# A fused attention and FFN layer: P times V grouped by two score tiles, and another order of work in the last pair of heads

**Trace summary.** The page is one execution under the profiler, slowest core; times in us unless marked ns, Lnnn a source line. Parts: engine busy times, 40 slices in busy tenths (PEclk is TensorE's granted clock), DMA queues, the critical chain, the costliest instruction groups (busy, mean ns, idle before and its releaser), DMA issues.

```text
span 326.5 us, 4326 instructions; the slowest of 8 cores (322.3 to 326.9 us)
## 1 busy us (share of the span) xinstructions
PE 311.9 (96%) x1581; PEld 230.5 (71%) x1581; DVE 178.1 (55%) x368; ACT 141.1 (43%) x209; POOL 177.9 (54%) x89
## 2 busy tenths in 40 slices
PE   4899999999999999999997999999999999999993
PEld 1688888876565555555665888888888888888882
DVE  0743616788666656662297777465564552322265
ACT  2235621215545545578648564545435444122210
POOL 4616299939999999991045075674665750000000
PEclk9699999999999999999999999999999999999998
DMA  5969999998735670132321042321311000000002
GB/s 66 294 168 210 397 216 222 263 276 295 199 87 113 133 157 18 26 123 83 97 66 65 23 164 73 112 83 64 128 67 64 0 2 0 0 2 1 1 32 96
DMA packets 14829, 36.63 MB, mean 112 GB/s; under 512 B 3844, under 2 KB 4696, under 8 KB 13784
## 3 DMA queue, kind: packets, MB, share of 16 engines
q1 hardware_dynamic: 14808, 36.36, 40.3%
HBM read 26.80 MB, written 5.24 MB: 98 GB/s over the span
## 4 chain that ended last, share of the span: by engine, by line
PE 86%; DVE 7%; DMA 3%; ACT 1%; SPq 1%; issue 1%; DVEq 0%
PE psum L1168 27%; PE psum L1075 11%; PE psum L1193 11%; PE psum L1004 8%; PE psum L971 7%; PE psum L1033 7%; PE psum L1057 6%; PE psum L1030 3%; DMA raw<-in_wqkv 2%; PE psum L1155 2%; PE psum L1061 1%; PE psum L1138 1%; DVE x_own_res_lo L849 1%; PE psum L995 1%; DVE stats L884 1%; DVE wug_mixed L845 1%
## 5 line engine op out<-in xcount | busy, mean ns | idle before, releaser
L1168 PE MATMUL psum<-xt,wug_part 128*128 128x512 f32 x384 | 90.1, 390 | 0.0
L1168 PEld LDWEIGHTS psum<-xt,wug_part 128*128 128x128 f32 x384 | 72.1, 188 | 15.6
L555 POOL TENSOR_TENSOR wug_part<-wug_mixed,wug_part 128x1024 fp32r<-128x1024 f32 x16 | 39.2, 2455 | 45.0 <-ACT wug_part L627 45.0
L634 ACT ACTIVATE probs<-psum 128x1024 f32<-128x1024 f32 (+1 forms) x40 | 37.6, 940 | 34.8 <-PE psum L1061 34.6
L797 DVE CUSTOM_DVE_ANT_0 masked_rows<-psum,row_mask 128x256 f32<-128x256 f32 (+1 forms) x64 | 34.2, 557 | 17.5 <-PE psum L1004 16.3
L1193 PE MATMUL psum<-wd_hi,h_part 128*128 128x512 f32 (+1 forms) x136 | 39.9, 376 | 0.0
L1075 PE MATMUL psum<-probs,v_all 128*33 128x512 f32 (+7 forms) x256 | 38.4, 413 | 0.0
L1004 PE MATMUL psum<-k_stacks,q_stacks 96*128 96x512 f32 (+1 forms) x96 | 36.9, 413 | 0.1
L845 DVE TENSOR_TENSOR wug_mixed<-wug_raw 128x512 f32<-128x512 f32 x32 | 30.6, 999 | 0.3 <-POOL wug_part L555 0.3
L910 DVE SCALAR_TENSOR_TENSOR hidden<-psum,ws_ug,silu 128x512 f32<-128x512 f32 x16 | 12.0, 752 | 34.3 <-PE psum L1168 32.8
L561 POOL TENSOR_TENSOR rot_part<-wd_raw,rot_part 128x512 fp32r<-128x512 f32 x16 | 21.1, 1320 | 15.2 <-ACT rot_part L656 15.2
(11 more groups left out here) (112 smaller groups left out, 423.6 us busy)
## 6 DMA issues: line engine op xcount, KB each, us to landing
wug_raw<-in_wug SPq DMA_DIRECT2D x16, 512.0 KB, 3.4
wd_raw<-in_wd SPq DMA_DIRECT2D x4, 1024.0 KB, 10.9
q_stacks<-q_parts SPq DMA_DIRECT2D x24, 128.0 KB, 3.8
k_stacks<-stage_k SPq DMA_DIRECT2D x24, 128.0 KB, 3.8
k_stacks<-k_parts SPq DMA_DIRECT2D x12, 256.0 KB, 5.0
q_parts<-stage_q SPq DMA_DIRECT2D x4, 512.0 KB, 11.0
k_parts<-stage_k SPq DMA_DIRECT2D x2, 1024.0 KB, 8.4
raw<-in_wqkv SPq DMA_DIRECT2D x7, 256.0 KB, 7.5
```

Of the source, the lines that this page charges most:

```text
L555: nc.gpsimd.tensor_tensor(wug[f % 3][1], mixed_of(f), words(wug[f % 3][0]), ALU.subtract).then_inc(wug_done, 1)
L634: nc.scalar.activation(probs[g % NP][:, 0:n], bank(2 * (g % 2), n), ACT.Exp, scale=SCALE).then_inc(exp_done, 1)
L1168: mm = nc.tensor.matmul(bank(banks[f % 2]), wug[f % 3][wp][:, which, k, :], xt[xp][:, k, :], start=n == 0 and x == 0, stop=n == KT - 1 and ...
```

**Starting point.**

| what | value |
|---|---|
| time, median of 3 runs | 328.85 us (328.05 to 330.11) |
| profiled execution: its own time, span of the slowest core | 329.61 us, 326.5 us |
| TensorE busy, granted clock of core 5 | 311.9 us (96%), 0.996 |
| VectorE, ScalarE, GpSimd busy | 178.1, 141.1, 177.9 us |
| 100 to 120 us: TensorE, VectorE, ScalarE busy | 20.00, 12.24, 10.19 us |
| 170 to 180 us: TensorE, VectorE, ScalarE busy | 7.91, 8.34, 7.90 us |
| one row reduction on VectorE (512 columns) | 0.69 us |
| spread of the inverse sums, fp32, on the chain | 1.05 us |
| 512-column matmuls of the residual (L1116), from start to start | 0.23 to 0.24 us |

**Computes.**

```python
# x: (4, 1024, 512); 16 heads of 32
qkv = x @ w_qkv
scores = where(causal, q @ k.T / sqrt(32), -1e10)
out = softmax(scores) @ v
x = layernorm(x + out @ w_out)
# FFN, fwht = normalised Walsh-Hadamard transform
u = fwht(x * SU_ug) / 64
h = silu(u @ W_gate.T * s_gate) * (u @ W_up.T * s_up)
y = fwht(h * SU_dp) / 64 @ W_down.T * s_dp
x = layernorm(x + y)
```

**Change tried.** P times V is issued in odd tiles only, for two tiles (g - 4 and g - 3). In the last pair, ScalarE copies the even head's output and VectorE the odd head's; the two stores of the sums go first and have a semaphore of their own. For the last two quarters the reciprocal is split in two fp32r parts, loaded by two DMAs, and spread by one fp32r matmul over 8 rows. All residual products come ahead of the last quarter's; the first mix of the FFN weights goes ahead of the last pair's copy, and the second behind the layer norm. Three weight loads are issued later, and the first weight split on GpSimd goes ahead of its first rotation splits.

```diff
+def times_v_at(g):
+    return [t for t in (g - LAG - 1, g - LAG) if t >= 0] if g % 2 else []
...
 # TensorE
-                    if g >= LAG:
-                        times_v(g - LAG)
+                    for t in times_v_at(g):
+                        times_v(t)
...
                     elif kind == "inverse":
-                        pe.wait_ge(inverse_ld[h % 2], 16 * (h // 2 + 1))
-                        mm = nc.tensor.matmul(out, select[:, :], sums[h % 2], start=True, stop=True)
+                        if h < 2:
+                            pe.wait_ge(inverse_ld[h], 16)
+                            mm = nc.tensor.matmul(out, select[0:KT, :], sums[h], start=True, stop=True)
+                        else:
+                            pe.wait_ge(inverse_ld[h % 2], 48)
+                            mm = nc.tensor.matmul(out, select_r[:, :], sums_parts[h % 2], start=True, stop=True)
...
+                for t in range(TT):
+                    pe.wait_ge(res_done, t + 1)
+                    for part in range(2):
+                        nc.tensor.matmul(bank(t), eye_r[:, :], x_res[part][:, t, :], start=False, stop=False)
                 for half in range(2):
-                    tiles = range(half * TT // 2, (half + 1) * TT // 2)
-                    for t in tiles:
-                        pe.wait_ge(res_done, t + 1)
-                        for part in range(2):
-                            nc.tensor.matmul(bank(t), eye_r[:, :], x_res[part][:, t, :], start=False, stop=False)
                     pe.wait_ge(o_split, 2 + half)
-                    for t in tiles:
+                    for t in range(half * TT // 2, (half + 1) * TT // 2):
                         product(t, KT - 1).then_inc(y_full, 1)
...
 # SyncE
+                    if pair == PAIRED - 1:
+                        sp.wait_ge(last_out, 1)
+                        for one in range(2):
+                            sp.dma_start(sum_cols[1][(row0 + one) * DH:(row0 + one + 1) * DH, :],
+                                         o_out[1][one * ODD_HEAD + DH:one * ODD_HEAD + VW, :]).then_inc(last_sums, 16)
...
+                    if g == PER_PAIR + 1:
+                        sp.dma_start(wd_raw[1], io["wd"][1]).then_inc(wd_ld[1], 16)
+                    if g == 2 * PER_PAIR + 1:
+                        sp.wait_ge(bf_done, BUTTERFLY)
+                        sp.dma_start(wd_raw[3], io["wd"][3]).then_inc(wd_ld[3], 16)
+                    if g == 3 * PER_PAIR + 1:
+                        sp.wait_ge(consts_done, 1)
+                        sp.dma_start(wo_raw, io["wout"]).then_inc(wo_ld, 16)
...
 # VectorE
                     nc.vector.reciprocal(sum_cols[kt % 2], sum_cols[kt % 2]).then_inc(inverse_done, 1)
+                    if kt >= 2:
+                        dve.wait_ge(inverse_done, 3 * (kt - 2) + 3)
+                        nc.vector.tensor_copy(inverse_part[kt % 2][0][:, :], sum_cols[kt % 2]).then_inc(inverse_done, 1)
+                        dve.wait_ge(inverse_done, 3 * (kt - 2) + 4)
+                        nc.vector.tensor_tensor(inverse_part[kt % 2][1][:, :], sum_cols[kt % 2],
+                                                words(inverse_part[kt % 2][0][:, :]),
+                                                ALU.subtract).then_inc(inverse_done, 1)
...
                 row_item(AT[("inverse", 2, 0)])
+                dve.wait_ge(pv_done, NT - LAG)
+                mix(0)
+                dve.wait_ge(pv_done, NT)
+                dve.wait_ge(o_st[1], 128)
+                odd = slice(ODD_HEAD, ODD_HEAD + VW)
+                nc.vector.tensor_copy(o_out[1][odd, :], psum[odd, OUT_BANKS[1] * BANK:OUT_BANKS[1] * BANK + QN]
+                                      ).then_inc(last_out, 1)
                 o_low(2)
...
-                mix(1)
...
                 inverse_std(TT - 1)
+                mix(1)
```

More of the change, by code:

```diff
@@ L179, in build @@
         had = [sb(f"hadamard{s}", [P, P], F32R) for s in range(2)]
-        select = sb("select", [KT, P], F32)
+        select = sb("select", [2 * KT, P], F32)
+        select_r = sb("select_f32r", [2 * KT, P], F32R)
+        inverse_part = [[sb(f"inverse_part{part}_{s}", [P, QN * KT // P], F32R) for part in range(2)] for s in range(2)]
         neg = [sb(f"neg_max{s}", [P, 16], F32) for s in range(2)]
@@ L231, in build @@
         wo = [at(f"wo{s}", STACKS + s * 2048, [KT, D], F32R) for s in range(2)]
+        sums_parts = [at(f"sums_parts{s}", XR + 21504 + s * QN, [QN], F32R, 2 * KT) for s in range(2)]
         row_mask = at("row_mask", XR + 22528, [BANK])
@@ L285, in build @@
         o_st = [sem(f"o_stored{s}") for s in range(4)]
+        last_out, last_sums = sem("last_odd_head_read"), sem("last_sums_stored")
         inverse_done = sem("inverse_done")
@@ L416, in store_o @@
                         first = one * ODD_HEAD
-                        sp.dma_start(sum_cols[kt % 2][dst, :],
-                                     o_out[pair % 2][first + DH:first + VW, :]).then_inc(o_st[pair % 4], 16)
+                        if pair < PAIRED - 1:
+                            sp.dma_start(sum_cols[kt % 2][dst, :],
+                                         o_out[pair % 2][first + DH:first + VW, :]).then_inc(o_st[pair % 4], 16)
                         sp.dma_start(o_half[kt % 2][dst, :],
@@ L422, in load_inverse @@
                 def load_inverse(kt):
-                    sp.wait_ge(inverse_done, kt + 1)
+                    sp.wait_ge(inverse_done, kt + 1 if kt < 2 else 3 * (kt - 1) + 2)
                     if kt >= 2:
                         sp.wait_ge(rows_full, AT[("inverse", kt - 2, 0)] + 1)
-                    sp.dma_start(sums[kt % 2], sum_cols[kt % 2]).then_inc(inverse_ld[kt % 2], 16)
+                    if kt < 2:
+                        sp.dma_start(sums[kt % 2], sum_cols[kt % 2]).then_inc(inverse_ld[kt % 2], 16)
+                        return
+                    for part in range(2):
+                        sp.dma_start(words(sums_parts[kt % 2][part * KT:(part + 1) * KT, :]),
+                                     words(inverse_part[kt % 2][part][:, :])).then_inc(inverse_ld[kt % 2], 16)
                 sp.dma_start(wd_raw[2], io["wd"][2]).then_inc(wd_ld[2], 16)
@@ L448, in _ @@
                 load_max(0)
-                for i in range(2):
-                    sp.dma_start(wd_raw[i], io["wd"][i]).then_inc(wd_ld[i], 16)
+                sp.dma_start(wd_raw[0], io["wd"][0]).then_inc(wd_ld[0], 16)
                 load_max(1)
                 staged_wait(sp, q_staged[2:] + k_staged[2:])
[L453 to L456, removed]
                 def load_wug(f):
@@ L562, in low_rot @@
                                             four(words(rot_part[0][r % 2])), ALU.subtract).then_inc(rot_split, 1)
+                low_wug(0)
                 for r in rots_at(0):
                     low_rot(r)
-                low_wug(0)
                 low_wug(1)
@@ L645, in _ @@
                         nc.scalar.copy(wo[0][:, k, :], wo_raw[:, k, :]).then_inc(wo_hi, 1)
-                pair_out(PAIRED - 1)
+                act.wait_ge(pv_done, NT)
+                act.wait_ge(o_st[1], 128)
+                nc.scalar.copy(o_out[1][0:VW, :], psum[0:VW, OUT_BANKS[1] * BANK:OUT_BANKS[1] * BANK + QN]).then_inc(o_read, 1)
                 o_high(2)
@@ L668, in _ @@
                 high_wug(0)
-                high_wug(1)
                 act.wait_ge(small_ld, 64)
-                act.wait_ge(scales_done, 4)
+                act.wait_ge(scales_done, 5)
                 for t in range(TT):
@@ L690, in _ @@
                     nc.scalar.copy(xt[0][:, k, :], bank(k)).then_inc(xt_hi, 1)
+                high_wug(1)
                 load_table(ACT.Silu)
@@ L765, in _ @@
                 dve.wait_ge(small_ld, 64)
+                nc.vector.tensor_copy(select_r[:, :], select[:, :]).then_inc(scales_done, 1)
                 nc.vector.tensor_scalar(su_ug[:, :], su_ug[:, :], float(D) ** -0.5, None, ALU.mult).then_inc(scales_done, 1)
                 nc.vector.tensor_tensor(ws[:, 0:FT], ws[:, 0:FT], su_dp[:, :], ALU.mult).then_inc(scales_done, 1)
-                dve.wait_ge(scales_done, 3)
+                dve.wait_ge(scales_done, 4)
                 nc.vector.tensor_scalar(ws[:, 0:FT], ws[:, 0:FT], float(INTER) ** -0.5, None,
@@ L772, in inverse @@
                 def inverse(kt):
-                    for pair in (2 * kt, 2 * kt + 1):
-                        dve.wait_ge(o_st[pair % 4], 64 * (pair // 4 + 1))
-                    nc.vector.reciprocal(sum_cols[kt % 2], sum_cols[kt % 2]).then_inc(inverse_done, 1)
+                    dve.wait_ge(o_st[2 * kt % 4], 64 * (kt // 2 + 1))
+                    if kt < KT - 1:
+                        dve.wait_ge(o_st[(2 * kt + 1) % 4], 64 * (kt // 2 + 1))
+                    else:
+                        dve.wait_ge(last_sums, 32)
+                    nc.vector.reciprocal(sum_cols[kt % 2], sum_cols[kt % 2]).then_inc(inverse_done, 1)
+                    if kt >= 2:
```

(18 more changed lines are left out.)

**Estimate beforehand.** TensorE, without idle time between 86 and 156 us, was taken as bound by its instruction stream in attention. Sum: 7.6 - 2.4 - 2.0 + 1.5 + 0.5 = about 5 us, so 323.5 us, range 319.5 to 327.5.

**Effect.** New time over old: 1.0086, so slower.

| what | before | after |
|---|---|---|
| time, median | 330.11 us (19 runs beside those of after) | 334.32 us (19 runs) |
| ratio, after to before | | 1.0086 (95% interval 1.0060 to 1.0113) |
| profiled execution: its own time, span of the slowest core | 329.61 us, 326.9 us | 332.06 us, 330.0 us |
| start to first scores, eight cores | 67.4 to 72.6 us | 66.8 to 72.5 us |
| first scores to first output projection, eight cores | 86.2 to 87.4 us | 86.2 to 94.0 us |

The change is slower by 0.9%. All ratios here leave out disturbed runs (one die slowed, or over 1.5% above the fastest run of the same kernel), while medians hold them; the profiled executions of the first two experiments were such runs, so their traces are read for waits and landings and not compared in time. The four rows above the last are read from the timelines, by the starts of the first matmuls of each kind.

A forecast was written before the change was run, and what follows sets the result against it.

The forecast's parts named there:

- VectorE's row reductions: Rival in attention: they pace TensorE every double tile, 0.6 us and more; with reciprocal waits 332 us; over 1% slower: 0.06.
- The grouping's gain: P times V blocks in attention: 0.4 us each, 19 of 38 left, 7.6 us less; stalls give back 2.4 us.
- The reciprocals' longer wait: Attention, odd pairs: VectorE's reciprocal waits 1 to 2 us longer for the stored sums, twice; about 2 us back.
- The last pair's chain: Last pair, layer norm: with mixes moved, earlier reciprocal and residual products first, the first statistics start about 1.5 us earlier.
- The spread in parts: Broadcast of inverse sums: fp32 (1.05 us) becomes one short matmul, 0.8 us each; second-last quarter's may be eaten; 0.5 summed.

The follow-up runs named there:

- the first two experiments: The changed kernel with the three weight loads issued where they were: 0.997; the changed kernel with next pairs' keys and queries requested ahead of the row of maxima: 0.9945.

**Why the prediction was wrong.**

The main cause of the measured outcome: TensorE stood still for the keys of the next pairs of heads, 1.3 to 4.5 us per core instead of 0 to 1.1 us, and in four of eight cores its granted clock then fell to 0.50 for several microseconds. The slowest core took 94.0 us for attention, where no core took more than 87.4 us before. With those keys asked for earlier, ahead of the load of the row of maxima, the waits fell to 0 to 1.0 us and the ratio from 1.0086 to 0.9945. Of the change's parts, the three weight loads moved to just behind the key loads are the costly one: alone they make the kernel before 1.0167 times as long (from two runs), and with them put back the changed kernel is at 0.997.

- *The weight loads were left out of the sum.* The prediction had no term for them. With the loads moved and nothing else changed, the last keys of a pair landed 6.1 to 8.7 us after issue instead of 5.5 to 6.4 us. Key loads and weights share the DMA engines; the Trainium skill says in "DMA: Bandwidth & Descriptors", section "Issuing engines are not separate DMA queues", that transfers of different issuing engines "ultimately run on the same 16 DMA engines and interleave with each other". Here SyncE issues both, and the trace agrees: the order of issue did not keep 1 MB of weights, issued 0.5 us behind the keys, from lengthening them.

- *No look at what a faster TensorE runs into.* The prediction took TensorE's lack of idle time to mean that its instruction stream alone bounds the stage. The keys had been landing within about 0.1 us of their use: issued at 85.09 us, landed after 5.5 us, read at 90.69 us. The grouping puts part of P times V behind the item that reads the keys, so that TensorE is ready for it sooner: for the second new pair 7.4 to 7.7 us after the first request, instead of 8.6 or 8.7 us. Alone it made waits of 0.4 to 3.0 us per core and measured 1.0018 instead of a gain.

- *The price of a wait.* The rivals named were VectorE's row reductions and the reciprocals; the clock was in none. In the slowest core, 4.0 us of waiting went with about 9 us more in attention than the 84.7 to 85.5 us of the cores that hardly wait; the other 5 us are half-speed work: a block of 1.85 us took 3.56 us behind a wait of 2.22 us. The Trainium skill describes this in "TensorE: Matmul & The Clock Gate", section "HAM oscillation — how this bites in real kernels": a wait for data puts the array back to its lower clock, and the next work starts slow. The trace agrees in kind and differs in the rhythm: the kernel described there waits in every turn for longer than its work of about 2 us takes, and here one wait of 2.22 us in an otherwise full stream was enough.

- *The grouping's gain was mis-sized.* Forecast were 0.4 us for each of 19 blocks of P times V saved, less 0.15 us of stall in each of 16 double tiles (two score tiles with one joint block): 5.2 us. By the traces 38 blocks became 20, so 18 were saved, and measured without the key waits two tiles take 4.23 instead of 4.31 us: 0.08 us each, or about 1.4 us over the stage. Joining two blocks does save the 0.13 us inside it (1.42 against 1.55 us). The other 0.28 us of the 0.4 were the time by which the row items ahead of and behind a block exceed the 0.23 us of back-to-back matmuls elsewhere, and that time was not the block's: the 46 row items of 512 columns took 17.0 to 17.2 us of TensorE's stream before, and 17.2 to 18.1 us with the grouping alone. Ahead of the scores such an item takes 0.34 us with or without a block before it; ahead of another row item, in one core without key waits, it took 0.31 to 0.41 us in eight cases of eleven and up to 0.72 us in the others, at VectorE's pace.

- *The reciprocals' longer wait did not come.* Forecast were 2 us given back by VectorE waiting longer for the stored sums. It waited 0 to 1.13 us for the first of them, where before it waited 0.33 to 0.66 us, and not at all for the second in either kernel.

- *The last pair's chain was right in kind, and smaller.* The layer norm's first statistics came about 0.9 us sooner after the start of the output projection in seven cores (11.7 or 11.8 against 12.65 us), not 1.5 us, and the stretch to the transposes took 14.7 or 14.8 instead of 15.6 us. Two things were not seen. The first mix of the FFN weights, put ahead of VectorE's copy of the last odd head, sometimes waits for these weights: one core idled 2.82 us there, TensorE then 2.3 us, and the stretch took 18.6 us. And TensorE waits 1.8 us in all for the normalised rows instead of 1.3 us; with the chain's parts in, some cores lose their clock from 160 to 190 us. With the grouping and the moved loads left out, the change's work in the last pair measured 0.9961 (0.9918 to 1.0003).

- *The spread in parts* was put at 0.8 us for each of two, with one of them perhaps eaten. Its single matmul holds TensorE 0.40 to 0.43 us instead of 1.05 us, so about 0.6 us each.

With the key waits out of the way and the first mix late, the changed kernel took 0.9936 (0.9893 to 0.9978) of the kernel before, median 328.1 us: the gain in reach was about 2 us, not 5. Left open: what the late mix is worth by itself (0.9936 against 0.9945 cannot be told apart), what besides the weights delayed the keys in the worst cores, and how the loss would split in a kernel whose waits do not sit on the slowest core.

**What to carry to other kernels.**

Before making a fully busy engine faster, find the transfers that land just ahead of their use, by issue time, landing time and the start of the reader; where nothing is idle, the slack may be near zero and a gain of 1 us turns into a wait. A large load that "has time" should not be issued right behind a small one that is due: look for a stretch in which nothing urgent is in flight. On eight cores the slowest sets the time, so an event that hits some of the cores costs as soon as one of them ends last; here the core with 94.0 us in attention ended last although it had begun 4.3 us sooner than the slowest core before. Read the waits and the clock of all cores, not those of one.

**What was unexpected of the hardware.**

- A wait of about 2 us was enough to bring TensorE to 1.2 GHz in some cores and not in others: in the changed kernel, the clock fell in the four cores whose longest wait for keys was 2.2 to 2.7 us and stayed in the four with 1.3 to 2.1 us; with the last pair's work alone it fell behind 1.9 us, and with the grouping alone it stayed behind 2.4 us in one core and fell behind 2.0 and 2.3 us in two others.
- 1 MB issued 0.4 to 1.5 us behind a load of 256 KB lengthened that load, although it was issued later: in the kernel before from 5.5 to 6.4 us to 6.1 to 8.7 us, in the changed kernel from 4.3 to 5.0 us to 5.3 to 7.2 us.
- A block of fp32 P times V has a fixed part of 0.13 us that is saved when two blocks join (1.42 against 0.99 + 0.56 us), while the row items around it take as long without it (46 of them 17.0 to 17.2 us before, 17.2 to 18.1 us after).
